# Attention operands placed by six transfers of 128 rows, and row maxima entered by a selector matmul

### Which function is being tuned?

```python
x = x + _L1_attn_a_ref(_layernorm(x, axis=-1), L1_attn_a_w_qkv, L1_attn_a_w_proj, L1_attn_a_b_proj)
# q, k, v = projections of x; 16 heads, queries and keys of 8 features per head
# scores = q @ k^T * scale   (causal in layer 2 a, rotary positions in layer 2 b)
# out    = softmax(scores) @ v, then the output projection
```

### What was edited?

The contraction is 64 rows in every matmul of the attention, with each of the six pairs of parts spread over every eighth partition, so that one transfer of 128 rows places a pair for both halves: 6 transfers instead of 12 for a slot and attention. VectorE makes the doubled parts ahead of the low parts, and SyncE takes them in that order. The maxima go into no rows of the operand: the copied, turned maxima are the moving operand of one more matmul into the same bank in each unit (two in the causal attention), whose stationary operand is a selector of zeros and ones, already loaded. The four transfers of maxima for a slot and attention are gone, and the operand tile is filled with zeros by one ScalarE instruction instead of two. The tables of the order of stages and of unread matmuls are new; the entries of WARM sum to 488, and to 424 before (220 and 268 for the two slots, 202 and 222 before).

```diff
@@ -62,7 +62,6 @@
 PAIRS = len(PARTS_Q)
-PARTS = 8 * PAIRS
@@ the tables of order (TURNS) and of unread matmuls (WARM), both written anew for every engine @@
     "sync":
-        "0000111011000011101100011010110001011011",
+        "000111000111000111000111",
...
 WARM = (
-    {0: 8, 2: 5, 3: 9, 4: 5, 7: 3, 8: 1, 9: 1, 11: 2, 21: 1, 30: 4, 44: 1, 59: 1, 66: 3, 67: 1, 80: 1,
...
+    {0: 13, 1: 2, 2: 20, 3: 15, 5: 2, 6: 2, 7: 1, 9: 2, 23: 2, 34: 1, 42: 4, 45: 1, 46: 1, 63: 2, 66: 3,
...
@@ -785,10 +785,9 @@
             for s in (yield 9):
                 if s == 0:
                     prepare_scalar(act)
-                for side in range(2):
-                    last = act.activation(qk[s][:, :, side], w["ident"][:, 0:1].unsqueeze(2).to_broadcast([P, 8, SEQ]), ACT.Identity,
-                                          scale=0.0, bias=float(side))
-                last.then_inc(*sig("qk_set", s).up())
+                act.activation(qk[s][:].rearrange("p i side n -> p i (side n)"),
+                               w["ident"][:, 0:1].unsqueeze(2).to_broadcast([P, 8, 2 * SEQ]), ACT.Identity, scale=0.0)\
+                   .then_inc(*sig("qk_set", s).up())
             for t in range(TT):
                 for s in (yield 17 + 18 * t):
                     qkv, prod, sc, ex, att, tmp, oa, mx, sm = L0a_buf(s)
@@ -862,6 +861,10 @@
             dve_done(dve, dve.tensor_tensor(rest, src, dst(0), ALU.subtract))
             dve_done(dve, dve.tensor_copy(dst(1), rest))
             return dve.tensor_tensor(dst(2), rest, dst(1), ALU.subtract)
+
+        def max_row(hh, pair):
+
+            return w["sel3"][64 * hh:64 * hh + 64, pair, :]
 
         def att_steps():
 
@@ -941,19 +944,12 @@
             if a.diff:
                 yield from rstd_gpsimd(pool, 40, 1e-5, n=16)
 
-        def part_rows(r, c):
-
-            return slice(r + c, r + c + 29, 4) if c < 4 else slice(r + 28 + c, r + 28 + c + 15, 2)
-
         def place_pair(sp, s, c):
 
-            parts = att_split(s)[2]
-            for hh in range(2):
-                r = 64 * hh
-                placed = sig("placed", s)
-                placed.raised += 16
-                sp.dma_start(qk[s][part_rows(r, c)].rearrange("p i side n -> p i (side n)"),
-                             part_row(parts, c)[r:r + 64, :]).then_inc(placed.sem, 16)
+            placed = sig("placed", s)
+            placed.raised += 16
+            sp.dma_start(qk[s][c:c + 121:8].rearrange("p i side n -> p i (side n)"),
+                         part_row(att_split(s)[2], c)).then_inc(placed.sem, 16)
 
         def att_sync(sp, a):
 
@@ -967,21 +963,12 @@
                 sp.wait_ge(*sig("part_ready", s).next(sp))
                 place_pair(sp, s, 3)
             for s in (yield 8):
+                sp.wait_ge(*sig("parts_doubled", s).next(sp))
+                place_pair(sp, s, 2)
+                place_pair(sp, s, 4)
                 sp.wait_ge(*sig("low_ready", s).next(sp))
                 place_pair(sp, s, 1)
                 place_pair(sp, s, 5)
-                sp.wait_ge(*sig("parts_doubled", s).next(sp))
-                place_pair(sp, s, 2)
-                place_pair(sp, s, 4)
-            for half in range(2):
-                for s in (yield 19 + 3 * half):
-                    sp.wait_ge(*sig("maxT_copied", s).next(sp))
-                    for hh in range(2):
-                        src = att_rows(s, half)[64 * hh + 12 * half:64 * hh + 12 * half + 12, :]
-                        dst = att_buf(s)[0][64 * hh + PARTS:64 * hh + PARTS + 3, half * 4:(half + 1) * 4]
-                        placed_ = sig(f"max_placed{half}", s)
-                        placed_.raised += 16
-                        sp.dma_start(dst, src).then_inc(placed_.sem, 16)
 
         def att_tensor(pe, a):
 
@@ -1013,7 +1000,7 @@
                 if m == 0:
                     pe.wait_ge(*sig("v_copied", s).next(pe))
                     pe.wait_ge(*sig("ones_set", s).next(pe))
-                    pe.wait_ge(*sig("placed", s).next(pe, 16 * 2 * PAIRS))
+                    pe.wait_ge(*sig("placed", s).next(pe, 16 * PAIRS))
                 elif m == 1:
                     quiet[s] = None
                 elif m < 7:
@@ -1031,7 +1018,7 @@
                                       skip_group_check=True)
                 for i in range(2 * hq, 2 * hq + 2):
                     for hh in range(2):
-                        r = slice(64 * hh, 64 * hh + PARTS)
+                        r = slice(64 * hh, 64 * hh + 64)
                         last = pe.matmul(o[hh][:, i % 2, 0:keys], qs[r, i, qt * P:(qt + 1) * P], ks[r, i, 0:keys], start=not a.causal, stop=True,
                                          skip_group_check=a.causal)
                 last.then_inc(*sig("s_ready", s).up())
@@ -1070,8 +1057,6 @@
                 elif hh == 0:
                     pe.wait_ge(*sig("max_taken", s).next(pe, 2))
                     quiet[s] = 3
-                if pair % 4 == 0 and hh == 0:
-                    pe.wait_ge(*sig(f"max_placed{pair // 4}", s).next(pe, 32))
                 qs, ks = att_buf(s)[0:2]
                 if a.causal:
                     for half in range(2):
@@ -1080,10 +1065,18 @@
                                   w["caus"][r, half, P:2 * P].unsqueeze(1).to_broadcast([64, 2, P]), start=True, stop=False,
                                   skip_group_check=True)
                 r = slice(64 * hh, 64 * hh + 64)
+                tops = att_rows(s, pair // 4)[r]
+                if a.causal:
+                    for kt in range(TT):
+                        pe.matmul(bank(s, hh, SEQ - kt * P, kt * SEQ), max_row(hh, pair), tops[:, kt * P:SEQ], start=False, stop=False,
+                                  skip_group_check=True)
+                else:
+                    pe.matmul(bank(s, hh).rearrange("p (kt q) -> p kt q", kt=TT), max_row(hh, pair),
+                              tops.unsqueeze(1).to_broadcast([64, TT, SEQ]), start=True, stop=False, skip_group_check=True)
                 for kt in range(TT):
                     q0 = P if a.causal and kt == 1 else 0
                     last = pe.matmul(bank(s, hh, SEQ - q0, kt * SEQ), ks[r, pair, kt * P:(kt + 1) * P], qs[r, pair, q0:SEQ],
-                                     start=not a.causal and kt == 0, stop=kt == 1, skip_group_check=True)
+                                     start=False, stop=kt == 1, skip_group_check=True)
                 last.then_inc(*sig("st_ready", s).up())
                 if pair >= 2 and pair % 2 == 0 and hh == 1:
                     weigh(s, pair // 2 - 1)
@@ -1142,11 +1135,11 @@
             for s in (yield 7):
                 x, rest, parts = att_split(s)
                 dve.wait_ge(*sig("part_ready", s).next(dve))
+                dve.tensor_copy(parts[:, 2, 0], parts[:, 3, 0])
+                dve.tensor_copy(parts[:, 4, 1], parts[:, 3, 1]).then_inc(*sig("parts_doubled", s).up())
                 dve.tensor_tensor(parts[:, 1, 0], rest[:, 0:SEQ], parts[:, 3, 0], ALU.subtract)
                 dve.tensor_tensor(parts[:, 5, 1], rest[:, SEQ:2 * SEQ], parts[:, 3, 1], ALU.subtract)\
                    .then_inc(*sig("low_ready", s).up())
-                dve.tensor_copy(parts[:, 2, 0], parts[:, 3, 0])
-                dve.tensor_copy(parts[:, 4, 1], parts[:, 3, 1]).then_inc(*sig("parts_doubled", s).up())
             def take_maxima(s, m):
 
                 qt, hq = m % 2, m // 2
@@ -1162,7 +1155,7 @@
 
                 dve.wait_ge(*sig("max_taken", s).next(dve, 4))
                 n5 = spare[s][:].rearrange("p t (two r) -> p t r two", two=2)
-                split_max(dve, s, half, lambda part: n5[:, :, 12 * half + 4 * part:12 * half + 4 * part + 4])\
+                split_max(dve, s, half, lambda part: n5[:, :, 8 * part + 4 * half:8 * part + 4 * half + 4])\
                     .then_inc(*sig("copies_ready", s).up())
 
             def divide(s):
```

More of the change, by code:

```diff
@@ L87 @@
     "gpsimd":
-        "01001011000101100100110110100000010011111111000000000111111111001010000000001111"
-        "111111000000000111111111000111010011010011000101101100010101010110100111",
+        "0110010001010101010101011010000010001111111100000000011111111100101000000000111"
+        "1111111000000000111111111000111010011010011000101101100010101010110100111",
     "scalar":
-        "00110101010001000110000010001010100010101100100110010010101111010110110101010100"
-        "01000101011001010010101010110100101011011110101111011010100111001010001100000000"
@@ L93 @@
[L93 to L98, removed]
@@ L99 @@
-    "tensor":
[L100 to L109, removed]
@@ L110 @@
-    "vector":
[L111 to L120, removed]
+        "0101010101000100010100010000101010001010100101010101010010111101101010110100011"
@@ new lines @@
+        "0001001010110101011001001011010011000111011110110110110101001110010010001010000"
+        "0001000101010101010101011011011101110101011010101001000010010100101010011101010"
```

(28 more changed lines are left out.)

### What does the profiler show before the change?

One profiled execution on the slowest core, in us unless ns is written; L12 is line 12 of the kernel. 1 busy time (PEld: TensorE's weight loads), 2 busy tenths in 40 slices (PEclk: granted clock), 3 DMA queues, 4 the chain that ended last, 5 costly groups with the idle time before them and its releaser, 6 DMA issues.

```text
span 923.7 us, 13658 instructions; the slowest of 8 cores (917.7 to 923.7 us)
## 1 busy us (share of the span) xinstructions
PE 733.3 (79%) x5102; PEld 504.2 (55%) x5102; DVE 586.3 (63%) x1439; ACT 398.1 (43%) x891; POOL 219.9 (24%) x280
## 2 busy tenths in 40 slices
PE   5000378998997679999989899698888986989998
PEld 4000354666665455666666546554555474457776
DVE  4999857664758887378455656654655467556553
ACT  1300024664665436555634454155423522644432
POOL 3455646323500515054100000000000130012121
PEclk9555589998999969699999999899978998999999
DMA  7950000000000000000011000110011001000000
GB/s 192 310 168 0 0 1 1 1 1 1 1 1 1 1 1 1 1 1 1 1 35 32 5 2 9 35 31 1 2 39 34 2 25 36 12 1 1 1 1 12
DMA packets 18770, 23.10 MB, mean 25 GB/s; under 512 B 4496, under 2 KB 15504, under 8 KB 18448
## 3 DMA queue, kind: packets, MB, share of 16 engines
q1 hardware_dynamic: 18704, 22.23, 8.3%
HBM read 15.47 MB, written 0.26 MB: 17 GB/s over the span
## 4 chain that ended last, share of the span: by engine, by line
PE 46%; DVE 34%; ACT 5%; issue 4%; POOL 4%; SPq 3%; DMA 2%; DVEq 1%; POOLq 0%; ACTq 0%
PE psum L475 7%; PE psum L1299 5%; DVE maxima L1157 5%; SPq L955 3%; PE psum L502 3%; PE psum L483 2%; PE psum L1371 2%; DVE arena L678 2%; POOL rstd L430 2%; DVE arena L673 2%; PE psum L1269 2%; PE psum L1085 2%; PE psum L1303 2%; PE psum L1060 2%; PE psum L1333 2%
## 5 line engine op out<-in xcount | busy, mean ns | idle before, releaser
L475 PE MATMUL psum<-L0a_wqkv,ident 128*128 128x192 f32 x848 | 185.7, 361 | 5.6 <-DMA L0a_wqkv<-in_L0a_wqkv 5.6
L475 PEld LDWEIGHTS psum<-L0a_wqkv,ident 128*128 128x128 f32 x848 | 153.1, 210 | 27.8 <-issue 26.4
L429 POOL TENSOR_SCALAR rstd<-mv 128x2 f32<-128x2 f32 (+3 forms) x56 | 13.5, 242 | 517.6 <-DVE mv L416 310.7
L1157 DVE TENSOR_REDUCE maxima<-psum 128x4 f32<-128x1024 f32 (+1 forms) x64 | 72.0, 1152 | 49.3 <-PE psum L1035 49.1
L483 PE MATMUL psum<-ident,tok 128*128 128x128 f32 x52 | 12.3, 323 | 98.2 <-DVE tok L656 89.0
L926 ACT ACTIVATE arena<-psum 128x512 f32<-128x512 f32 (+1 forms) x128 | 69.3, 570 | 44.6 <-PE psum L1085 44.2
L483 PEld LDWEIGHTS psum<-ident,tok 128*128 128x128 f32 x52 | 6.3, 155 | 104.1 <-DVE tok L656 88.3
L1442 ACT ACTIVATE arena<-psum,maxima 128x128 f32<-128x128 f32 (+1 forms) x128 | 49.2, 391 | 31.6 <-DVE maxima L1510 31.1
L1299 PE MATMUL psum<-arena 64*128 64x128 f32 (+1 forms) x256 | 57.1, 347 | 3.0 <-ACT arena L1428 3.0
L430 POOL TENSOR_TENSOR rstd<-rstd,minus_half 128x2 f32<-128x2 f32 (+3 forms) x58 | 56.6, 976 | 4.8
L1470 POOL TENSOR_TENSOR arena<-arena,minus_half 128x8 f32<-128x8 f32 x32 | 54.8, 1714 | 2.7
(11 more groups left out here) (423 smaller groups left out, 1675.2 us busy)
## 6 DMA issues: line engine op xcount, KB each, us to landing
qk<-arena SPq DMA_DIRECT2D x96, 64.0 KB
L1f_w<-in_L1f_w SPq DMA_DIRECT2D x2, 2048.0 KB, 14.3
L0f_wqkv<-in_L0f_wqkv SPq DMA_DIRECT2D x2, 768.0 KB, 8.6
L3b_dec<-in_L3b_dec SPq DMA_DIRECT2D x1, 768.0 KB, 8.6
L0f_w<-in_L0f_w SPq DMA_DIRECT2D x2, 341.0 KB, 8.7
L0a_w<-in_L0a_w SPq DMA_DIRECT2D x2, 256.0 KB, 6.1
L0f_wo<-in_L0f_wo SPq DMA_DIRECT2D x2, 256.0 KB, 8.3
L2f_w<-in_L2f_w SPq DMA_DIRECT2D x2, 256.0 KB, 9.4
```

What stands on the lines that cost most here:

```text
L475: pe.matmul(bank(s, quiet[s], 192, 320), w["ident"][:], w["L0a_wqkv"][:, 0:192], start=True, stop=True, skip_group_check=True)
L1157: dve.tensor_reduce(maxima[s][:, at:at + 4].rearrange("p (i h) -> p h i", h=2), psum[s][:, first * BANK:(first + 2) * BANK].rearrange("p ( ...
```

### How long did it take before?

| | |
|---|---|
| time, median of 3 runs | 923.36 us (922.95 to 924.41) |
| span of the profiled execution, slowest core | 923.7 us (cores 917.7 to 923.7) |
| TensorE matmul busy | 733.3 us, 79% |
| VectorE busy | 586.3 us, 63% |
| ScalarE busy | 398.1 us, 43% |
| GpSimd busy | 219.9 us, 24% |
| mean granted TensorE clock, slowest core | 0.898 |
| attention transfers | 96 of 64 KB (line 955), 32 of 6 KB (line 984) |
| chain that ended last | PE 46%, DVE 34%, ACT 5%, issue 4%, POOL 4%, SPq 3%, DMA 2% |
| unread matmuls | 848 instructions (two per matmul), 185.7 us |

### Did it help?

The kernel now needs 2.0% more time.

The kernel with the change takes 943.22 us (median of 5 runs, 940.36 to 943.73), the kernel before beside it 924.05 us. The ratio is 1.0197, with an interval of 1.0176 to 1.0218: 2% slower, or 18 us. Now and then the cores of one die run a whole execution at a lower clock, so the ratios, each to the kernel before run beside it, leave such slow executions out.

What follows compares the result with a forecast made beforehand. The prediction took the end to be set by a chain passing from engine to engine for both sequences, with serial SyncE issues starting each attention. Sum: -18 - 6 - 3 + 12 + 2 = -13 us, giving 910 us, range 898 to 924.

Steps and rivals of the forecast that it cites:

- counted unread matmuls by number: Unread TensorE matmuls rise from 424 to 488, mostly in early stages that wait for VectorE; charged 2 us.
- a filler that hides eight issues: Third attention: eight SyncE issues, 695.40 to 700.7, run beside sixteen unread matmuls of 5.01 us; three hidden placements give 2 us each.
- each placement on the chain: SyncE's serial issues at the start of attention sublayers: five of eight placements on the chain, 3.6 us each, 18 us gained.
- 24 us in all: Gain from six instead of twelve issues: 18 us for five placements on the chain, 6 us for three hidden ones.
- charged half of 24.6 us: Selector matmuls on TensorE, 61,440 columns, 24.6 us; part hides behind the exponentials, so 12 us charged.
- the 0.43 us that the forecast gave the matmuls of a unit: Attention unit: its matmuls take 0.43 us against 570 ns for its exponential, so part of the selector work hides.
- The transfers of maxima: Dropped transfers of maxima, issues of 1.54 us for two plus a landing, mostly beside other work; counted as 3 us gained.
- strongest case for the other side: TensorE carries all 24.6 us, order and early unread matmuls cost some 10, only 18 gained: 940 us; slower given 0.12.

### Why was the prediction wrong: a clock that was not in the sum?

**The outcome and its main cause.** The forecast was 910 us, faster; measured were 943 us, slower by 18 us. The main cause is TensorE's clock in the third, causal attention. The new table leaves two unread matmuls (four instructions) instead of eight ahead of the turn of the second half of the row maxima. With two, seven of eight cores in the profiled execution run this attention at 1.2 GHz, 65 to 66 us for the first sequence instead of 47 to 50. With eight put back and nothing else touched, the changed kernel's ratio to the kernel before fell from 1.0197 to 1.0020. With six taken away from the kernel before, that kernel rose to 1.0217 by this alone. So the table costs 16 to 20 us at one place, as much as the whole slowdown. Of the 33 us between forecast and measurement this is about half; the other half is taken up under "The sum again".

**The step that failed.** The prediction counted unread matmuls by number: from 424 to 488, mostly in early stages, 2 us, and the clock had no term in its sum. What counted was where they stood: the entry that fell from eight to two cost 16 to 20 us. It had read sixteen instructions and 5.01 us of them as a filler that hides eight issues, hence as time to be won back. They also did a second thing: TensorE had waited for VectorE's maxima, its clock had fallen to 1.2 GHz, and the clock rose again while they ran. The profile before had shown it, with a granted clock of 0.50 from 696 to 702 us, 0.84 from 702 to 704 us and 1.00 after that. The clock by stretches in that attention, read beside this one entry of the new table, would have raised the question.

**Why it costs so much there.** At 1.2 GHz the causal attention is bound by TensorE. On core 0 of the changed kernel a unit (mask, selector and score matmuls) follows the one before it by 1.10 us, on core 5, at full clock, by 0.66 us (start us, us, instruction):

```profile
704.62 0.42 PE L1064 MATMUL psum<-caus,identb 64*64 64x256 bf16 x2
704.97 0.50 PE L1071 MATMUL psum<-arena,sel 64*128 64x256 bf16 x2
705.27 0.52 PE L1078 MATMUL psum<-qk 64*128 64x256 bf16 x2
705.72 0.42 PE L1064 MATMUL psum<-caus,identb 64*64 64x256 bf16 x2
```

```profile
709.52 0.30 PE L1064 MATMUL psum<-caus,identb 64*64 64x256 bf16 x2
...
710.18 0.30 PE L1064 MATMUL psum<-caus,identb 64*64 64x256 bf16 x2
```

The state lasts: PE is busy in 10.00 of every 10 us from 700 to 750 us, at 0.50 all the while. The Trainium skill, page "TensorE: Matmul & The Clock Gate", section "What's actually happening", says that a monitor of activity sets the clock by how busy the engine has lately been, and that the throttled state is the default which activity releases. The fall at the waits agrees. The long stretch at 0.50 with no idle time in it shows that "busy" in the profile's sense is not the whole of it. The causal attention, bf16 matmuls on 64 rows with groups of f32 products of the values in between, ran for more than 50 us without a rise on seven cores. There the rise came at 749 to 761 us, during f32 matmuls on 128 rows (on core 0, 3.75 us of them from 756.29 us on). With eight unread matmuls it came while these ran, and on core 5 with two it came at 702.6 us, less than 2 us behind them. Which property of the work decides was not tried and stays open.

**The transfers: right in number, the way shown only in part.** The prediction gave six instead of twelve issues 3.6 us for each placement on the chain and 24 us in all. From the first issue to the first score matmul the first attention took 9.93 us before and 6.30 us (469.08 to 475.38, core 0) in the changed kernel with eight unread matmuls, the 3.6 us of the forecast. With twelve transfers put back into that kernel the ratio rose from 1.0020 to 1.0293, 25 us. But with twelve the clock is lower too: the cores spend 61 to 68 us of the four attentions at 1.2 GHz, with six 14 to 34 us. So the clock, which the forecast did not have, may hold part of the 25 us; how much was not separated. The gain hangs on the order, too: with the old order and table, the new transfers and selectors together gave a ratio of 1.0044. If the selectors cost 11 us there as well (next point), all the dropped transfers, those of the maxima included, gave back only some 7, an estimate. There the operands had landed while TensorE still ran unread matmuls placed for the longer wait.

**The selector matmuls: right in size.** They were charged half of 24.6 us. Issuing 96 of them a second time, 20 us of work, cost 9 us by the ratios and 8.7 to 9.7 us by the stretches between residual additions. Scaled by columns (61,440 against 49,152) that is 11 us for all of them, an estimate, against the 12 us of the sum. The half was a choice and not worked out: the 0.43 us that the forecast gave the matmuls of a unit stands in none of its rows.

**The transfers of maxima** were given 3 us. No run separated them.

**The sum again.** With the clock kept in the third attention the kernel stands at 1.0020, not at the forecast's 0.986, 15 us off. By subtraction: twelve transfers, selectors and the new tables (eight unread matmuls in place) are 27 us slower than the kernel before; about 11 of that are the selectors; so some 16 us, net of what the dropped transfers of maxima give, lie in the new order and table outside that one place, where the forecast charged 2 us for the unread matmuls, nothing for the order, and took 3 us off for those transfers; the six saved transfers then give 25 us back. This split holds for twelve transfers only. With six, the new order and table (the eight in place) are no slower than the old ones: the ratios are 1.0020 and 1.0044. Most of the 16 us arises in the attentions. Averaged over the cores, the kernel with twelve transfers is 3.9 us behind the kernel before at the residual addition that stands there at about 462 us, ahead of the attentions, and 26.6 us behind at the one at about 824 us, after them; in between its cores spend 61 to 68 us at 1.2 GHz, those of the kernel before 27 to 38. The local attentions ahead of them, from 338 to 469 us in the changed kernel, take longer too: 129.7 to 131.2 us on six of the eight cores, where the kernel before took 118.2 to 122.8; but the changed kernel enters them 2 to 6 us earlier. These six cores run at 1.2 GHz from about 406 to 420 or from 440 to 460 us:

```profile
440.00:450.00 10.00, 10.00 (x41) 6.47 (x39) 2.70 (x11) 3.54 (x15) 0.00 (x0) 0.50 0.01 2
450.00:460.00 10.00, 10.00 (x38) 6.66 (x38) 3.39 (x14) 3.34 (x14) 0.89 (x2) 0.50 0.00 1
```

That is core 0 of the changed kernel: for each stretch of 10 us the busy us and instructions of PE, PEld, DVE, ACT and POOL, then the granted clock, the share of the DMA engines and GB/s. The kernel before had such a stretch too, at another place (370 to 380 us at 0.50), so the clock is not all of this difference. How the 16 us divide between order and clock was not tried and stays open. The prediction's strongest case for the other side, 940 us, came near the measured time by another sum: it had TensorE carry all of the selector matmuls, and it does not.

### What carries over to other kernels?

Before unread matmuls are counted as waste, look at the granted clock in the stretch where they stand: those right behind a wait, ahead of a run of small matmuls, may be what brings the clock back, and six of them were worth 16 to 20 us here. When one core of eight ends 24 us ahead of the others, compare its clock by stretches with theirs; it is an experiment that the profile has already made. And a shortened wait is only won if the work laid out to fill it is shortened with it: the saved transfers were worth 25 us in the new order, while with the old order and its unread matmuls the whole change of transfers and selectors came out at a ratio of 1.0044.

### What did the runs show of the hardware that was not expected?

- TensorE stayed at 1.2 GHz for more than 50 us with PE busy without a gap, while it ran the causal attention, mostly matmuls on 64 rows; it was back at 2.4 GHz within the 4.42 us of eight unread f32 matmuls on 128 rows.
- Which core gets the clock back differs from core to core and from execution to execution of one program. In the profiled execution core 5 had it back at 703 us and seven cores did not; in the other timed executions it was other cores, two to four each time, that ended early, at 906 to 918 us, with the higher clocks (0.918 to 0.934). The kernel before with two unread matmuls had it back at about 716 us on cores 2 and 4 and only at about 757 us on core 0. The time is set by the slowest of eight cores, so one such place is enough.
- A transfer of 128 rows takes as long to issue and land as one of 64: 0.60 us and then 2.4 us for 128 KB, against 0.61 and 2.36 us for 64 KB.
